# Group normalisation and per-row attention: every row written out, the transpose of x taken from the image, statistics spread over rows 8 to 60

**Trace summary.** One profiled execution on the slowest core, in us unless ns is written; L12 is line 12 of the kernel. 1 busy time (PEld: TensorE's weight loads), 2 busy tenths in 40 slices (PEclk: granted clock), 3 DMA queues, 4 the chain that ended last, 5 costly groups with the idle time before them and its releaser, 6 DMA issues.

```text
span 3885.6 us, 144060 instructions
## 1 busy us (share of the span) xinstructions
PE 3790.3 (98%) x44133; PEld 2976.9 (77%) x44133; DVE 3713.4 (96%) x6114; ACT 3081.1 (79%) x8193; POOL 2429.5 (63%) x3089
## 2 busy tenths in 40 slices
PE   4999999999999999999999999999999999999998
PEld 3777777777777777777777777777777777777777
DVE  5999999999999999999999999999999999999998
ACT  2788878888788887878878788787888888888786
POOL 1657566575665656566575665756657566575787
PEclk9999999999999999999999999999999999999999
DMA  7999999999999999999999999999999999998988
GB/s 188 215 210 216 214 210 214 213 213 214 210 214 209 214 216 209 213 210 214 215 209 215 211 215 211 211 213 209 212 210 212 215 213 213 211 205 182 177 179 177
DMA packets 2441865, 809.15 MB, mean 208 GB/s; under 512 B 2179072, under 2 KB 2441600, under 8 KB 2441600
## 3 DMA queue, kind: packets, MB, share of 16 engines
q1 hardware_dynamic: 2311040, 679.97, 89.7%
q10 hardware_dynamic: 130560, 125.86, 11.8%
HBM read 134.42 MB, written 134.22 MB: 69 GB/s over the span
## 4 chain that ended last, share of the span: by engine, by line
PE 50%; DVE 29%; issue 12%; ACT 4%; POOL 2%; DVEq 2%; DMA 1%; SPq 0%; ACTq 0%; POOLq 0%
PE s_pair L298 14%; PE qk_bank L276 14%; PE o_bank L314 10%; DVE p_lo L437 10%; DVE neg_max L429 10%; PE v_bank L286 6%; DVE bn L461 4%; ACT prob L394 3%; PE xt_bank L268 3%; POOL p_hi L600 2%; PE v_bank L283 1%; DVE o_norm L456 1%; DVE rsum L449 1%; DVEq L461 1%; DVE v_lo L443 1%
## 5 line engine op out<-in xcount | busy, mean ns | idle before, releaser
L600 POOL TENSOR_SCALAR p_hi<-prob 128x1024 f16<-128x1024 f32 x1024 | 1072.7, 1048 | 1403.1 <-ACT prob L394 1105.4
L394 ACT ACTIVATE prob<-s_pair,neg_max 128x256 f32<-128x256 f32 x4096 | 1610.8, 482 | 256.2 <-DVE neg_max L429 115.3
L437 DVE SCALAR_TENSOR_TENSOR p_lo<-prob,p_hi 128x1024 f16<-128x1024 f32 x1024 | 1357.7, 1326 | 54.8 <-POOL p_hi L600 37.2
L429 DVE TENSOR_REDUCE neg_max<-s_pair 128x4 f32<-128x1024 f32 x1024 | 1238.6, 1210 | 16.0 <-PE s_pair L298 15.1
L374 ACT ACTIVATE qk<-qk_bank,b_in 128x256 f32<-128x256 f32 x2048 | 861.5, 472 | 482.0 <-PE qk_bank L276 476.1
L298 PE MATMUL s_pair<-qk 64*128 64x256 f32 x8192 | 1164.7, 403 | 1.2 <-ACT qk L374 1.0
L276 PE MATMUL qk_bank<-xc,w_norm 128*128 128x256 f32 x4096 | 1160.1, 406 | 0.0
L616 POOL TENSOR_TENSOR y_ring<-image,o_norm 128x256 f32<-128x256 f32 x1024 | 1042.5, 1018 | 4.4 <-DMA out_dram<-y_ring 3.0
L276 PEld LDWEIGHTS qk_bank<-xc,w_norm 128*128 128x128 f32 x4096 | 695.1, 189 | 393.1 <-issue 337.7
L314 PE MATMUL o_bank<-v_hi,pt_lo 128*128 128x65 f16 x8192 | 851.2, 193 | 37.4 <-issue 19.5
L298 PEld LDWEIGHTS s_pair<-qk 64*128 64x128 f32 x8192 | 707.1, 186 | 219.8 <-issue 171.9
(11 more groups left out here) (72 smaller groups left out, 2075.9 us busy)
## 6 DMA issues: line engine op xcount, KB each, us to landing
out_dram<-y_ring SPq DMA_DIRECT2D x512, 256.0 KB, 2.8
image<-in_x_dram ACTq DMA_DIRECT2D x480, 256.0 KB, 3.4
pt_hi<-p_hi SPq DMA_TRANSPOSE x1024, 3.8
pt_lo<-p_lo SPq DMA_TRANSPOSE x1024, 3.2
image<-in_x_dram SPq DMA_DIRECT2D x4, 2048.0 KB, 16.3
w_in<-in_L_conv_W_qkv_dram SPq DMA_DIRECT2D x1, 192.0 KB, 2.4
b_in<-in_L_conv_b_qkv_dram SPq DMA_DIRECT2D x3, 0.5 KB, 2.1
```

The source lines that it names most:

```text
L394: ins = act.activation(prob[:, m, c:c + TOK], s_bank[m][h][:, a * TOK:(a + 1) * TOK], ACT.Exp, bias=neg_max[:, m, h, a:a + 1])
L429: dve.tensor_reduce(neg_max[:, m, :, :].rearrange("p h a -> p (h a)"), s_pair[m][:, :].rearrange("p (b k) -> p b k", b=HEADS * J), AX.X, A ...
L437: dve.scalar_tensor_tensor(out=p_lo[:, v % 2, :], in0=prob[:, v % 2, :], scalar=P_SCALE, in1=p_hi[:, v % 2, :], op0=ALU.mult, op1=ALU.subt ...
L600: pool.tensor_scalar(p_hi[:, v % 2, :], prob[:, v % 2, :], P_SCALE, 1.0, ALU.mult, ALU.mult).then_inc(phi_done, 1)
```

**Timings so far.**

| quantity | before |
|---|---|
| median of 3 runs | 3886.53 us |
| profiled execution | 3887.38 us, span 3885.6 us |
| TensorE matmul busy | 3790.3 us, 98% |
| VectorE busy | 3713.4 us, 96% |
| ScalarE busy | 3081.1 us, 79% |
| GpSimd busy | 2429.5 us, 63% |
| DMA, transposes and stores (q1) | 679.97 MB, 89.7% of 16 engines |
| DMA, loads of images (q10) | 125.86 MB, 11.8% of 16 engines |
| DMA, instructions (q8 and q14) | 2.29 MB and 1.02 MB |
| mean granted TensorE clock | 0.997 of full speed |

**Task.**

```python
def _gn(v, G=32, eps=1e-5):
    g = v.reshape(B_, H_, W_, G, C_ // G)
    m = jnp.mean(g, axis=(1, 2, 4), keepdims=True)
    s = jnp.var(g, axis=(1, 2, 4), keepdims=True)
    return ((g - m) / jnp.sqrt(s + eps)).reshape(v.shape)

def _L0_conv_ref(x, W_qkv, b_qkv):
    qkv = jnp.einsum('bglc,dc->bgld', x, W_qkv) + b_qkv
    qkv = qkv.reshape(B, G, L, 3, H, c).transpose(3, 0, 1, 4, 2, 5)
    q, k, v = (qkv[0], qkv[1], qkv[2])
    score = jnp.einsum('bghlc,bghmc->bghlm', q, k) / scale      # scale = C ** 0.5
    score = jax.nn.softmax(score, axis=-1)
    out = jnp.einsum('bghlm,bghmc->bghlc', score, v)
    return out.transpose(0, 1, 3, 2, 4).reshape(B, G, L, C)

x = x + _L0_conv_ref(_gn(x), L0_conv_W_qkv, L0_conv_b_qkv)
```

**Modification.** All 1,024 steps, with the 8 ahead and the 8 behind, are written out, so no engine has a loop. The copy to `x_ring` on GpSimd is gone, and TensorE transposes from the image itself. The 32 `bn_stats` of the next image lie in rows 8 to 47, in four of every five rows, and the 23 operations in 13 of the last 16 rows, with their TensorE parts at the first, fifth and twelfth of these. `LAG`, the distance in rows from a finished row to the load that fills its place, follows `STATS_FROM` and goes from 20 to 8; so 28 chunks instead of 22 of the second image are requested in the first eight steps, beside those that come in turn.

```diff
-    FINISH = 12
-    STATS_FROM = ROWS - FINISH - GROUPS
+    FINISH = 16
+    STATS_FROM = 8
...
-        x_ring = sb("x_ring", [P, 4, J * C])
...
+        MEASURE_ROWS = ROWS - FINISH - STATS_FROM
...
-        STAT_MM_AT = (0, 2, 6)
-        STAT_OPS_AT = {0: ((1,),), 1: ((2,), (3,), (4,), (5,)), 2: ((6,), (7,)), 3: ((8, 9), (10,), (11,), (12,)),
-                       4: ((13,), (14,), (15,), (16,)), 5: ((17,), (18,), (19,), (20,)), 6: ((21,),),
-                       7: ((22,), (23,))}
+        STAT_MM_AT = (0, 4, 11)
+        STAT_OPS_AT = {0: ((1,),), 1: ((2,), (3,)), 2: ((4,), (5,)), 3: ((6,), (7,)), 5: ((8, 9), (10,)),
+                       6: ((11,), (12,)), 7: ((13,), (14,)), 8: ((15,), (16,)), 9: ((17,), (18,)),
+                       10: ((19,), (20,), (21,)), 12: ((22,), (23,))}
...
+            def step(i):
+                img, row = divmod(i, ROWS)
+                par = img % 2
+                what = coming = None
+                if 0 <= img < IMAGES - 1 and 0 <= row - STATS_FROM < MEASURE_ROWS:
+                    group = (row - STATS_FROM) * GROUPS // MEASURE_ROWS
+                    if group != (row - STATS_FROM - 1) * GROUPS // MEASURE_ROWS:
+                        what = (MEASURE, img + 1, group)
+                elif 0 <= img < IMAGES - 1 and row >= ROWS - FINISH:
+                    what = ("finish", img + 1, row - (ROWS - FINISH))
+                if 0 <= img < IMAGES - 1 and row < LAG:
+                    coming = (img + 1, 1 - par, ROWS - LAG + row)
+                elif 0 <= img < IMAGES - 2 and row >= LAG:
+                    coming = (img + 2, par, row - LAG)
...
+                if bring is not None:
+                    if 0 <= i < 2 * UNROLL:
+                        for c in range(i, CHUNKS - LAG // LOAD_ROWS, 2 * UNROLL):
+                            bring(i, 1, 1, c * LOAD_ROWS)
+                    if coming is not None and row % LOAD_ROWS == 0:
+                        bring(i, *coming)
                 order(run, next_image)
...
-                with eng.Fori(0, (STATS_FROM - start) // UNROLL) as t:
...
-                with eng.Fori(0, GROUPS // UNROLL) as t:
...
+            for i in range(-2 * UNROLL, BLOCKS + 2 * UNROLL):
+                step(i)
...
             def x_transpose(base, v, at):
-                m = v % 4
-                pe.wait_ge(ring_in, base + (v + 1))
+                par, row = at
...
-                    mm = pe.transpose(xt_bank[:, j * P:(j + 1) * P], x_ring[:, m, j * C:(j + 1) * C], ident[:, :])
+                    mm = pe.transpose(xt_bank[:, j * P:(j + 1) * P], image[:, par, row, j * C:(j + 1) * C], ident[:, :])
...
-            def refill(base, v, at):
-                par, row = at
-                if not known_below(base, 4 - v):
-                    wait_apart(pool, xt_done, base + (v - 3))
-                pool.tensor_copy(x_ring[:, v % 4, :],
-                                 image[:, par, bass.ds(row, 1), :].rearrange("p a c -> p (a c)")).then_inc(ring_in, 1)
...
                 run(0, p_high)
-                run(+6, refill)
                 run(-4, finish)
```

More of the change, by code:

```diff
@@ L108, in groupnorm_attention @@
         loaded = [sem(f"loaded{i}") for i in range(2)]
-        ring_in = sem("ring_in")
         stored = [sem(f"stored{i}") for i in range(2)]
@@ L160, in schedule @@
         def schedule(eng, order, share=None, bring=None):
-            def step(base, first_row, u, par, row=None, what=None, coming=None):
-                def run(lead, stage, *head):
[L168 to L175, removed]
+            def step(i):
[12 more added lines that the diff above has]
+                    coming = (img + 2, par, row - LAG)
+                def run(lead, stage, *head):
+                    v = i + lead
+                    if 0 <= v <= LAST:
+                        stage(*head, 0, v, (v // ROWS % 2, v % ROWS))
@@ L177, in next_image @@
                 def next_image(place):
                     if what is not None and (place == MEASURE) == (what[0] == MEASURE):
-                        share(base, u, par, what, place)
-                if coming is not None and u % LOAD_ROWS == 0 and bring is not None:
-                    bring(base, u, *coming)
-                order(run, next_image)
[L185 to L200, removed]
-                with eng.Fori(0, (STATS_FROM - start) // UNROLL) as t:
-                    for u in range(UNROLL):
-                        step(t * UNROLL + g + start, t * UNROLL + start, u, par, None, None,
-                             None if last else (img + 1, 1 - par, t * UNROLL + (ROWS - LAG + start + u), first))
-                with eng.Fori(0, GROUPS // UNROLL) as t:
[L206 to L216, removed]
@@ L218, in schedule @@
-            run_image(0, 0, True, False)
-            for img in range(1, IMAGES):
-                run_image(img, img % 2, False, img == IMAGES - 1)
+                        share(0, i, par, what, place)
+                if bring is not None:
[4 more added lines that the diff above has]
+                        bring(i, *coming)
@@ L411, in order, with bring @@
                 run(0, v_high)
-            def bring(base, u, img, par, row, free=False):
-                if not (free or base is None or known_below(base, LAG)):
-                    act.wait_ge(y_done, base + (u + LOAD_ROWS - LAG))
+            def bring(i, img, par, row):
+                if i >= LAG:
+                    act.wait_ge(y_done, i + LOAD_ROWS - LAG)
                 rows = bass.ds(row, LOAD_ROWS)
@@ L565, in share @@
                 if what[0] == MEASURE:
-                    if u == 0:
+                    if what[2] == 0:
                         dve.wait_ge(loaded[1 - par], (what[1] - 1 + par) * (8 * CHUNKS)
@@ L628, in _ @@
             pool.memset(half_ones[:, :], 2.0 / P).then_inc(const_done, 1)
-            pool.wait_ge(first_in[0], 16)
             def order(run, next_image):
                 run(0, p_high)
-                run(+6, refill)
                 run(-4, finish)
```

**Predicted.** TensorE's 3.65 us a row was taken as the bound, floor near 3,807 us, with VectorE holding most of the excess. Sum: 3,886.5 - 45 (statistics) + 5 (start) + 2 (code) = 3,848 us, range 3,826 to 3,880.

**After the run.** The kernel needs nearly the same time, 0.47% less.

| | before | after |
|---|---|---|
| median of 7 runs | 3887.12 us | 3868.59 us |
| lowest to highest | 3881.05 to 3889.72 | 3858.34 to 3875.13 |
| ratio, 95% interval | | 0.9953, 0.9939 to 0.9966 |

A forecast was written before the change was run, and what follows sets the result against it.

The forecast's parts named there:

- The floor and what lay above it: Whole kernel: TensorE's 3.65 us pattern gives a floor near 3,807 us; kernel some 80 us above, 4 us an image.
- The gain from thinning out the statistics: VectorE's bn_stats rows and the rows with the 23 operations: thinned out, they give back 3 of 4 us an image, 45 us.
- The copy is off the path: GpSimd's copy to the ring, 0.4 us a row: claimed off the path, with no gain of its own in the sum.
- less contention on VectorE: VectorE, without GpSimd's copy: claimed to meet less contention, as support for the 45 us gain; no size given.
- The price of written-out code: Fetching of written-out code: 2 us more, since the rows already written out show hardly any such wait.
- the strongest way to a slower kernel: DMA engines near saturation: three times the instruction traffic delays transposes or fetch, 0.06 us a row, 60 us; slower 0.08.
- The start: Kernel start: 28 chunks rather than 22 press on the transposes, bn_stats waits for the image 12 rows earlier; 5 us more.

**Why the gain was under half of the forecast.**

The changed kernel is 18.5 us faster (0.9953 of before), and that is the difference of two larger effects. Taking the copy away from GpSimd and spreading the statistics gain some 30 us together, and the copy alone nearly all of it (29 us with the statistics at their old places). Writing all rows out costs 12 us, since the fetched code delays the DMA transposes that TensorE waits for. The forecast had 45 us for the statistics, nothing for the copy and 2 us for the code.

**The floor and what lay above it: right.** The forecast had TensorE's pattern at 3.65 us a row, a floor near 3,807 us, 80 us above it, and 4 us of that in each of 15 images. In the last image, with neither loads nor statistics, the traces of both kernels show 3.658 us a row, and images 1 to 13 stood 4.2 us each above 3.655 us a row before. Of these, 3.2 us lay in rows 48 to 63, round the 23 operations, and only 0.3 us in rows 20 to 47 with `bn_stats`: there was next to nothing to win from leaving `bn_stats` out of every fifth row.

**The gain from thinning out the statistics: the step that failed.** It was to give back 3 of the 4 us an image, 45 us in all; images 1 to 13 went from 4.2 to 2.9 us above the pattern, with all parts of the change together. The waits of TensorE on VectorE did go, from 20.0 to 3.5 us where VectorE's division was last, but they were worth no 45 us, and the new places gain the less the more of the copy is gone. With loops and copy kept and `bn_stats` in every row of 16 to 47, they gained 11 us (ratio 0.9972). With all rows written out and the copy kept, they gained 15 us (3882.13 against 3897.35 us), and the waits on the division went from 17.8 to 6.7 us. With all rows written out and the copy gone, the old places were as good as the new ones (0.9958 against 0.9953). The two parts remove the same waits.

**"The copy is off the path": wrong, and this hid the main gain.** Putting the copy back into the changed kernel cost 16 us (0.9994 against 0.9953), and taking it out of the kernel with all rows written out and the old places gained 29 us (1.0032 against 0.9958), with the waits on the division going from 17.8 us to none. The copy's 0.4 us were not GpSimd's limit, and GpSimd stood idle a third of the time. What it did was to make VectorE's own operations longer, where VectorE has no time to spare. From the division of row 47 to that of row 55 of an image VectorE took 32.6 us with the copy and 30.8 us without, in the mean of images 1 to 13, and was idle for under 0.1 us in both; 1.8 us an image are 28 us in 15 images, as much as the 29 us gained. In these rows `y_ring` comes 0.4 us later behind the copy and meets the next operation of VectorE: `p_lo` took 1388 ns in the mean with the copy and 1277 ns without, and VectorE's small operations took 7.6 and 6.7 us an image in all (13 of them were long and ended with a `y_ring` in the trace with the copy, one in the trace without). The forecast had named less contention on VectorE as a support, and gave it no price. A wait that is easily taken for the cause is not it: VectorE's division waits for `y_ring` of two rows earlier, 80.2 us in all before and under 0.1 us after, and `y_ring` took 1018 ns in the mean with the copy ahead of it and 731 ns without. But in images 1 to 13 of the kernel before none of these waits lie in rows 18 to 55, and of the 20.0 us that products waited for the division 19.8 us lie in rows 52 to 56.

How much such a meeting costs one operation shows in the small ones: one on 32 elements took 0.72 us while `p_hi` ran on GpSimd, and ended within 0.05 us of it, where the same operation takes 0.17 us otherwise. In the Trainium skill, "SBUF — State Buffer", section "SBUF: two separate sides", the two engines share a pair of ports; a VectorE operation with two inputs in SBUF and a GpSimd operation that reads SBUF can't hold it together, and the one that comes second is blocked until the other ends. The trace agrees: this operation has two such inputs. Meetings with `p_hi` stay when the copy alone is taken out (41 of over 0.4 us, and 42 with the copy); it is the new places that make them fewer, to 16, and the sum of VectorE's small operations went from 7.6 to 5.3 us an image with both parts.

**The price of written-out code: 2 us taken, 12 us measured.** Written out and otherwise unchanged, the kernel before took 3897.35 us (1.0032, 1.0021 to 1.0042). The forecast reasoned that in the rows already written out TensorE hardly waits for its instructions. That looked at the wrong waiter: what a fetch costs shows at the landings of the transposes. In the middle of the kernel, from 300 to 3300 us, the fetch packets went from 206 to 494. In the changed kernel the median `pt_lo`, the transpose of the low part of the probabilities, took 4.8 us to land where a fetch began within it and 3.4 us where none did; such transposes went from 19% to 51% of all. Every one of the 60 or so late products that the changed kernel's images 1 to 13 owe to a landing, 24.0 us in all, had a fetch within its `pt_lo`. The forecast had named just this mechanism as the strongest way to a slower kernel, at 60 us; it was real at a fifth of that size. In the Trainium skill, "Runtime: NRT & Kernel Launch", section "Instruction fetch mechanics", code comes in blocks of 16 KiB and what it costs to cross from one to the next is mostly hidden. The packets on q8, a queue that carries instructions, are of that size (5.91 MB in 361), but here a cost shows, at the transposes: the measurement decides, and it says 12 us.

**Why a fetch hurts.** Packets of the transposes have 256 bytes and take 18 ns in the median, a fetch packet on q8 1072 ns in the mean. Of the changed kernel's transpose packets 0.5% took 200 ns or more, and 84% of the time of these began in the 1.5 us behind a fetch packet's start, where 15% of all transpose packets began. All the time of packets of 200 ns or more, divided by the 16 engines, was 201 us before and 510 us after, between 300 and 3300 us of the span. In the Trainium skill, "DMA: Bandwidth & Descriptors", section "Queues, rings and completion order", an engine takes turns among its queues a packet at a time, which fits; no run here shows the turns themselves. It takes the loads as well: with the loads of images 2 to 15 cut to an eighth and all fetching left, the waits fell from 24.0 to 1.3 us and the time to 3841.62 us. A fetch still made a landing 1.4 us later in the median there, but few products waited for it.

**The start: 5 us taken, 3 us or so measured.** With 28 chunks of the second image to load at the start, four traces show 253 to 258 us from ScalarE's first row of the first image to its first of the second, and with 22 chunks three traces show 250 to 253 us. The sign is right, and the size is within the spread of single runs.

**What to carry to other kernels.**

Before writing loops out, look at what waits for the landings of DMA transfers and how early they land, not only at whether an engine waits for its instructions: fetched code is DMA traffic in large packets. An operation on an engine with idle time is not off the path if it pushes what follows it there into the operations of the busy engine and makes them longer. Read a wait in the rows where time is lost, and not by its sum over the kernel. Before adding up the gains of two parts, ask whether they remove the same wait.

**What was not expected of the hardware.**

- Rows written out and nothing else changed brought 5.0 MB more of instructions, 0.6% of all bytes moved, and the unchanged 680 MB of transposes and stores took 97.9% of the DMA engines' time, not 89.7%.
- A VectorE operation on 32 elements took 0.17 or 0.72 us, by whether GpSimd's `p_hi` was running. `p_lo` on VectorE took 1.21 us where it met nothing, and 1.24 to 1.74 us by how much of `y_ring` on GpSimd it met, in the rows with the 23 operations.
- With loads at an eighth the transposes and the same fetches ran at 3.67 us a row in the mean of images 1 to 13 (waits on landings 1.3 us): the same transposes, stores and fetches are borne without the loads. What the stores add wasn't tried.
